# Stacked queries and keys of a two-layer attention kernel: one piece per head dimension, three loads per half instead of six

## The chip, the cores and the metric

The kernel runs on one core of a Trainium2 chip. The metric is device time in microseconds of one execution, as the median over runs. The engines of the core are TensorE (PE; its weight loads are PEld), VectorE (DVE), ScalarE (ACT), GpSimd (POOL) and SyncE (SP), which here issues nearly all DMAs.

## The reference

A batch of 32 sequences of 128 tokens with 256 features goes through two layers, each with a cross attention to a context of the same shape and a feed-forward part. What matters here is the attention, 16 heads of 16 dimensions, in both layers:

```python
q = _split_heads(hidden_states_query @ Wq.T + bq)
k = _split_heads(hidden_states_key @ Wk.T + bk)
v = _split_heads(hidden_states_key @ Wv.T + bv)
scores = jnp.einsum('bhqd,bhkd->bhqk', q * scale, k)
scores = scores + ((1.0 - attention_mask) * -10000.0)[:, None, :, :]   # layer 0 only
probs = jax.nn.softmax(scores, axis=-1)
ctx = jnp.einsum('bhqk,bhkd->bhqd', probs, v)
...
x = x + _L0_xattn_ref(_layernorm(x), ctx_1024, mask, ...)
x = x + _L0_ffn_ref(_layernorm(x), ...)
x = x + _L1_xattn_ref(_layernorm(x), ctx_1024, ctx_1024, ...)
x = x + _L1_ffn_ref(_layernorm(x), ...)
```

`_L0_ffn_ref` has weights of sign times a mean; `_L1_ffn_ref` routes tokens to 8 experts.

## The kernel before

The 32 sequences go in 8 groups of 4 (GT = 512 tokens). A group passes layer 0 attention, feed-forward, layer 1 attention, and its expert part runs inside the next group's stages. The first two groups and the last are written out, the five between are a loop (`Fori`).

Queries and keys are needed in more than bfloat16's precision. The projection of a group (256 features x 512 tokens, as two chunks of 128 features) is evacuated by ScalarE into `pf` (L403 for keys, L420 for queries) and split into three bfloat16 parts: `part0` by ScalarE (L441), the rest by GpSimd and VectorE (L446 to L464). `scratch_store` (L494) writes each part to a scratch tensor in memory, 256 KB a part. `stack_load` (L505) reads them back so that a head's dimensions lie on partitions: the tiles `qs` and `ks` have 98 partitions, 6 slots of 16 dimensions and two rows for the row maximum, and 16 heads x 512 tokens beside each. The six slots hold parts 0,0,1,1,0,2 of the queries and 0,1,0,1,2,0 of the keys, so that one product over 96 rows sums the six cross terms. A load fills one slot for one half of the tokens (256 of 512, two sequences): 16 partitions, 16 heads each, pieces of 256 bfloat16 (512 bytes), 128 KB in all. A half of a stack is six such loads, a stage has two halves of keys and two of queries, 24 loads.

An attention stage has 8 units (4 sequences x 2 halves of the heads). `max_scores` (L520) makes the scores of a unit for the row maximum; it waits ahead of a sequence's first unit for the half of both stacks that holds it, so units 0 to 3 need the first half and unit 4 is the first to need the second. The maximum is transposed and placed as two rows of `qs` by small DMAs (L794); the shifted scores (L609), the exponential (L765) and the products with the values (L625) follow. VectorE takes the row maxima (L689). Six units of `max_scores` run ahead.

The order on SyncE's queue, which issues all of this, is written out by hand:

```python
def body(g, last):
    attention_sync(sp, 0, g)
    store_k(1, g)
    load_k(1, g)
    if not last:
        ... c_raw, xa, mask_raw of group g + 1
    ... expert weights
    store_k(0, g + 1)
    store_q(sp, 1, g)
    load_q(1, g)
    attention_sync(sp, 1, g)
    if not last:
        for hf_ in range(2):
            load_k(0, g + 1, (hf_,))
            load_q(0, g + 1, (hf_,))
```

`c_raw` (L1305) is the next group's context, which ScalarE splits at L388 ahead of its evacuations of the feed-forward part (L886). Layer 0's attention begins on TensorE with a branch: it reads a flag that says whether the mask hides anything, and runs one of two versions of the stage; with these inputs the one without mask.

Of the kernel before, what the change touches and what calls it, by code (L numbers as in the profile page):

```python
# [13 lines left out]
P = 128  # L14
# [20 lines left out]
EARLY = 3  # L35
QK_SCALE = float(HD) ** -0.5

Q_PART = (0, 0, 1, 1, 0, 2)
K_PART = (0, 1, 0, 1, 2, 0)
WQ, WK, WV, WO = (0, 3), (1, 4), (2, 5), 6  # L40


def build(nc, x, ctxT, mask, wT, bq, bk, bv, bo, w1, w1T, b1, w2T, b2, rwT, rb, e1, e2, out):
# [9 lines left out]
    with ctx:  # L53
        def sb(name, shape, dt=F32):
            return ctx.enter_context(nc.sbuf_tensor(name, shape, dt))
# [42 lines left out]
        c_hi = sb("c_hi", [P, KC, GT], F32R)  # L98
        c_lo = sb("c_lo", [P, KC, GT], F32R)
        pf = sb("pf", [P, KC, GT])  # L100
        parts = sb("parts", [P, 3, KC, GT], BF16)
        v_sb = sb("v_sb", [P, 2, GB, NH, HD + 1])

        qs = sb("qs", [SR + 2, NH, GT], BF16)
        ks = sb("ks", [SR + 2, NH, GT], BF16)
        mask_raw = sb("mask_raw", [P, GB, P])
        mbias = sb("mbias", [P, GB, P])
        mparts = sb("mparts", [P, 3, GB, P], BF16)
# [285 lines left out]
        def k_scalar(act, l, g):  # L394
            p = key_split(l, g)
            first_bank = 0 if l == 0 else 2
            if l == 0:
                act.wait_ge(s_flo, count(IC * g))
            for n in range(KC):
                act.wait_ge(s_kvmm, 6 * (2 * g + l) + n + 1)  # L400

                act.wait_ge(s_pl, count(pool_splits(g) - 2) if l == 0 else pool_splits(g))
                act.activation(pf[:, n, :], ps[:, first_bank + n, :], ACT.Identity,  # L403
                               bias=bk_sb[:, l, n:n + 1]).then_inc(s_pev, 1)

        def q_scalar(act, l, g):
            p = query_split(l, g)
            for n in range(KC):
                act.wait_ge(s_qmm, KC * (2 * g + l) + n + 1)

                if l == 1:
                    last = isinstance(g, int) and g == NG - 1
                    act.wait_ge(s_pl, pool_splits(g) + (1 if last else 2))
                elif not (isinstance(g, int) and g == 0):
                    act.wait_ge(s_plq, g)
                else:
                    act.wait_ge(s_pl, 1)
                if l == 1:
                    act.wait_ge(s_flo, IC * (g + 1))
                act.activation(pf[:, n, :], ps[:, n, :], ACT.Identity,  # L420
                               bias=bq_sb[:, l, n:n + 1], scale=QK_SCALE).then_inc(s_pev, 1)

        def q_tensor(pe, l, g, t):
# [11 lines left out]
                mm.then_inc(s_qmm, 1)  # L435


        def part0_scalar(act, p):
            act.wait_ge(s_pev, KC * (p + 1))
            act.wait_ge(s_scr, 48 * p)  # L440
            act.activation(parts[:, 0], pf[:], ACT.Copy).then_inc(s_ph, 1)  # L441

        def part1_vector(dve, p, n):

            dve.wait_ge(s_pr, n + 1)
            dve.tensor_copy(parts[:, 1], pf[:]).then_inc(s_pm, 1)  # L446

        def query_split_vector(dve, g):

            p = query_split(1, g)  # L450
            dve.wait_ge(s_ph, p + 1)
            dve.tensor_tensor(pf[:], pf[:], parts[:, 0], ALU.subtract).then_inc(s_prq, 1)
            dve.wait_ge(s_prq, g + 1)
            dve.tensor_copy(parts[:, 1], pf[:]).then_inc(s_pm, 1)
            dve.wait_ge(s_pm, p + 1)
            dve.tensor_tensor(parts[:, 2], pf[:], parts[:, 1], ALU.subtract).then_inc(s_plq, 1)

        def rest_pool(pool, p):
            pool.wait_ge(s_ph, p + 1)
            pool.tensor_tensor(pf[:], pf[:], parts[:, 0], ALU.subtract).then_inc(s_pr, 1)  # L460

        def part2_pool(pool, p):
            pool.wait_ge(s_pm, p + 1)
            pool.tensor_tensor(parts[:, 2], pf[:], parts[:, 1], ALU.subtract).then_inc(s_pl, 1)  # L464

        def v_vector(dve, l, g, batches):
            v = 2 * g + l
# [28 lines left out]
        def stack_load(sp, dst, scr, part_of, s, p, v, halves=(0, 1)):  # L496

            for hf_ in halves:
                if hf_ == 0:
                    sp.wait_ge(s_scr, 48 * (p + 1))  # L500
                cols = slice(hf_ * GT // 2, (hf_ + 1) * GT // 2)

                sp.wait_ge(s_stmm, count(NU * (v - 1) + NU // 2 * (hf_ + 1)))
                for j, part in enumerate(part_of):
                    sp.dma_start(dst[j * HD:(j + 1) * HD, :, cols],  # L505
                                 scr[part].rearrange("(h d) n -> d h n", d=HD)[:, :, cols]).then_inc(s[hf_], 16)


        def max_scores(pe, v, b, u, masked):

            j = NU * v + 2 * b + u
            if u == 0:
                pe.wait_ge(s_qs[b // 2], 16 * NT * (v + 1))
                pe.wait_ge(s_ks[b // 2], 16 * NT * (v + 1))
            rows = slice(b * P, (b + 1) * P)
            for n in range(UH):
                h = UH * u + n
                if n % 4 == 0:
                    pe.wait_ge(s_max, count(2 * j + n // 4 - 1))
                mm = pe.matmul(ps[:, n // 4, (n % 4) * P:(n % 4 + 1) * P], qs[0:SR, h, rows], ks[0:SR, h, rows],  # L520
                               start=(n % 4 == 0), stop=True, skip_group_check=True)
# [52 lines left out]
        def attention_products(pe, l, g, masked):  # L574
# [16 lines left out]
            def shifted_scores(n):  # L591
                b, u = divmod(n, 2)
                j = NU * v + n
                pe.wait_ge(s_mrow[b % 2], 32 * (2 * v + b // 2 + 1))
                pe.wait_ge(s_exp, count(j - 1))
                if n == 0 and l == 0:
                    pe.wait_ge(s_pev, KC * (key_split(1, g) + 1))
                elif n == 1 and l == 0:
                    pe.wait_ge(s_vev, GB * (v + 2))
                elif n == 0 and g_is_later(g):  # L600
                    pe.wait_ge(s_mhlo, IC * g)
                elif n == 0:
# [186 lines left out]
        def attention_sync(sp, l, g):  # L789
            v = 2 * g + l  # L790
            for b in range(GB):
                sp.wait_ge(s_mtc, GB * v + b + 1)
                for k in range(2):
                    sp.dma_start(qs[SR + k:SR + k + 1, :, b * P:(b + 1) * P],  # L794
                                 mrow[k * NH:(k + 1) * NH, b % 2, :]).then_inc(s_mrow[b % 2], 16)
                if l == 0 and b == AHEAD // 2 - 1 and g_is_later(g):
                    expert_sync(sp, g - 1, range(RING))
# [463 lines left out]
        def _(sp):  # L1261
# [81 lines left out]
        def _(pool):  # L1343
# [437 lines left out]
```

## Time and profile before

| | |
|---|---|
| median of 3 runs | 1209.47 us |
| lowest, highest | 1205.37, 1215.79 us |
| span of the profiled execution, first to last instruction | 1209.0 us |
| TensorE busy | 887.2 us (73%), granted clock 0.872 on average |
| VectorE, ScalarE, GpSimd busy | 675.5 (56%), 419.5 (35%), 373.1 us (31%) |
| DMA | 115.08 MB in 179381 packets, mean 95 GB/s |

The span is that of the one execution which the profiler recorded; what that execution took outside its span isn't recorded, and the median of the timed runs lies 0.5 us above the span. No engine is busy throughout. Matmuls are pipelined, so their busy time is not time at their peak. "Issue" as a releaser is time in which an engine waited for nothing that the profile shows.

### The profile page before, as it was taken

Reading aid. Unit: us, or ns where it says so; the run is one execution under the profiler, and the core shown is the slowest. Engines: PE = TensorE matmul, PEld = TensorE weight load, DVE = VectorE, ACT = ScalarE, POOL = GpSimd, SP = SyncE. Lnnn points to the kernel's source line nnn. Section 1 sums busy time; section 2 is a strip of 40 time slices with the busy share of each in tenths; the row PEclk is TensorE's granted clock in tenths of the full one; section 3 lists DMA queues with packets and bytes.
Section 4 is the critical chain, followed back from the end, with each engine's and each line's share of the span. In section 5 each row is a group of like instructions: output and inputs, shape, how many; then the busy total and the mean of one; then the engine's idle time right before and its main releaser. Section 6 shows DMA issues by size and latency. Waiting matters only on the chain.

```text
span 1209.0 us, 21393 instructions
## 1 busy us (share of the span) xinstructions
PE 887.2 (73%) x7624; PEld 713.5 (59%) x7624; DVE 675.5 (56%) x1378; ACT 419.5 (35%) x594; POOL 373.1 (31%) x288
## 2 busy tenths in 40 slices
PE   5177586897768884788748888488783888769587
PEld 4166365676556763577635766357663676657466
DVE  5166645576455852557526576267653566557462
ACT  3153241542424432334314443144340443434242
POOL 4421321434114340243302443024330443224111
PEclk9699786898988988889879898689997988989889
DMA  7961675815847159362594545754555716756431
GB/s 226 126 115 50 97 98 92 147 36 79 108 105 132 53 81 124 78 116 67 80 110 93 100 83 81 93 104 99 94 82 73 142 60 96 96 117 88 69 82 36
DMA packets 179381, 115.08 MB, mean 95 GB/s; under 512 B 15440, under 2 KB 175952, under 8 KB 179280
## 3 DMA queue, kind: packets, MB, share of 16 engines
q1 hardware_dynamic: 178128, 109.38, 54.6%
q0 software_dynamic: 1152, 4.19, 1.2%
q8 instruction: 82, 1.34, 0.6%
q14 instruction: 19, 0.16, 0.1%
HBM read 83.12 MB, written 29.36 MB: 93 GB/s over the span
## 4 chain that ended last, share of the span: by engine, by line
PE 30%; DMA 21%; DVE 19%; issue 15%; SPq 12%; POOL 2%; ACT 2%; DVEq 0%; ACTq 0%; POOLq 0%
DMA qs<-q_scr 11%; SPq L505 7%; PE ps L863 6%; PE ps L1070 5%; PE ps L349 5%; DMA c_raw<-ctxT 5%; DVE mneg L689 5%; PE ps L520 4%; PE ps L850 4%; DMA q_scr<-parts 3%; DVE xn L314 3%; SPq L794 2%; PE ps L625 2%; DVE stats L303 2%; PE ps L609 2%
## 5 line engine op out<-in xcount | busy, mean ns | idle before, releaser
L689 DVE TENSOR_REDUCE mneg<-ps 128x4 f32<-128x512 f32 x256 | 162.8, 685 | 208.3 <-PE ps L520 207.8
L520 PE MATMUL ps<-ks,qs 96*128 96x128 bf16 x1024 | 105.2, 253 | 173.2 <-issue 105.3
L520 PEld LDWEIGHTS ps<-ks,qs 96*128 96x128 bf16 x1024 | 72.3, 113 | 200.5 <-issue 124.5
L765 ACT ACTIVATE prob<-ps 128x1024 f32<-128x1024 f32 x128 | 131.0, 1024 | 96.3 <-PE ps L609 94.4
L1044 POOL TENSOR_TENSOR ew_lo<-ew_raw,ew_hi 128x512 fp32r<-128x512 f32 x64 | 92.0, 1438 | 174.8 <-ACT ew_hi L1039 174.6
L758 ACT ACTIVATE mrow<-ps 32x128 bf16<-32x128 bf16 x64 | 17.0, 266 | 312.1 <-PE ps L589 311.9
L464 POOL TENSOR_TENSOR parts<-pf,parts 128x1024 bf16<-128x1024 f32 x24 | 51.4, 2140 | 237.8 <-DVE parts L446 237.8
L609 PE MATMUL ps<-qs,ks 98*128 98x128 bf16 x1024 | 85.9, 231 | 19.5 <-DMA qs<-mrow 12.8
L625 PE MATMUL ps<-prob,v_sb 128*17 128x128 f32 x2048 | 88.8, 296 | 14.5 <-DVE pvs L703 14.5
L609 PEld LDWEIGHTS ps<-qs,ks 98*128 98x128 bf16 x1024 | 66.8, 104 | 32.4 <-issue 16.4
L899 DVE CAST h_hi<-pf 128x512 fp32r<-128x512 f32 x64 | 44.8, 700 | 61.0 <-ACT pf L886 61.0
L886 ACT ACTIVATE pf<-ps,b_sb,alpha 128x512 f32<-128x512 f32 x64 | 48.9, 776 | 60.7 <-PE ps L850 37.5
L625 PEld LDWEIGHTS ps<-prob,v_sb 128*17 128x17 f32 x2048 | 49.2, 102 | 34.1 <-ACT prob L765 18.6
L708 DVE RECIPROCAL rsum<-ps 128x16 f32<-128x16 f32 x64 | 16.5, 258 | 90.6 <-PE ps L571 90.6
L1085 DVE SCALAR_TENSOR_TENSOR h_lo<-ps,h_hi 128x512 fp32r<-128x512 f32 x64 | 42.9, 679 | 41.7 <-ACT h_hi L1081 41.6
L1081 ACT ACTIVATE h_hi<-ps 128x512 fp32r<-128x512 f32 x64 | 38.2, 596 | 70.9 <-PE ps L349 70.1
L335 PE MATMUL ps<-ident,xn 128*128 128x128 f32 x200 | 41.3, 317 | 27.7 <-DVE xn L314 26.9
L460 POOL TENSOR_TENSOR pf<-pf,parts 128x1024 f32<-128x1024 f32 x24 | 51.1, 2130 | 32.6 <-ACT parts L441 32.5
L349 PE MATMUL ps<-xm_hi,ew_hi 128*128 128x512 f32 x128 | 57.3, 447 | 5.1 <-issue 2.6
L703 DVE COPY pvs<-ps 128x512 f32<-128x512 f32 x64 | 44.1, 689 | 27.1 <-PE ps L625 27.1
L850 PE MATMUL ps<-xT_hi,sign 128*128 128x512 f32 x128 | 43.0, 429 | 20.9 <-ACT pf L886 20.2
L901 DVE TENSOR_TENSOR h_lo<-pf,h_hi 128x512 fp32r<-128x512 f32 x64 | 53.1, 830 | 2.2
(153 smaller groups left out, 2080.2 us busy)
## 6 DMA issues: line engine op xcount, KB each, us to landing
ks<-k_scr SPq DMA_DIRECT2D x192, 128.0 KB, 7.0
qs<-q_scr SPq DMA_DIRECT2D x192, 128.0 KB, 8.3
ew_raw<-e SPq DMA_DIRECT2D x128, 128.0 KB, 2.8
k_scr<-parts SPq DMA_DIRECT2D x48, 256.0 KB, 2.4
q_scr<-parts SPq DMA_DIRECT2D x48, 256.0 KB, 2.2
c_raw<-ctxT SPq DMA_DIRECT2D x8, 512.0 KB, 10.5
xa<-x SPq DMA_DIRECT2D x8, 512.0 KB, 12.0
out<-xr POOLq DMA_DIRECT2D x7, 512.0 KB, 10.1
```

Of the source, the lines that this page charges most:

```text
L349: mm = pe.matmul(dst, l, r, start=(k == 0), stop=(k == len(terms) - 1))
L505: sp.dma_start(dst[j * HD:(j + 1) * HD, :, cols], scr[part].rearrange("(h d) n -> d h n", d=HD)[:, :, cols]).then_inc(s[hf_], 16)
L520: mm = pe.matmul(ps[:, n // 4, (n % 4) * P:(n % 4 + 1) * P], qs[0:SR, h, rows], ks[0:SR, h, rows], start=(n % 4 == 0), stop=True, skip_gro ...
L609: mm = pe.matmul(ps[:, 2 + 2 * u + k // 4, (k % 4) * P:(k % 4 + 1) * P], ks[:, h, rows], qs[:, h, rows], start=(k % 4 == 0), stop=True, sk ...
L625: mm = pe.matmul(ps[q:q + HD + 1, 6, (h // 4) * P:(h // 4 + 1) * P], v_sb[:, l, b, h, :], prob[:, u, k * P:(k + 1) * P], start=True, stop= ...
L689: dve.tensor_reduce(mneg[:, b % 2, u * UH + 4 * a:u * UH + 4 * (a + 1)], ps[:, a, :].rearrange("p (h k) -> p h k", k=P), AX.X, ALU.max, ne ...
L765: act.activation(prob[:, u, :], ps[:, 2 + 2 * u:4 + 2 * u, :], ACT.Exp).then_inc(s_exp, 1)
L850: mm = pe.matmul(ps[:, i % 2, :], sign1[:, c, i * P:(i + 1) * P], m[:, c, :], start=(m is xT_hi and c == 0), stop=(m is xT_lo and c == KC ...
L863: mm = pe.matmul(ps[:, 2 + b // 2, (b % 2) * D:(b % 2 + 1) * D], m[:, i % 3, b * P:(b + 1) * P], sign2[:, i, :], start=(i == 0 and m is h_ ...
L901: dve.tensor_tensor(h_lo[:, i % 3, :], hf[:, i % 2, :], h_hi[:, i % 3, :].bitcast(F32), ALU.subtract).then_inc(s_flo, 1)
L1044: pool.tensor_tensor(ew_lo[:, i % RING, :], ew_raw[:, i % RING, :], ew_hi[:, i % RING, :].bitcast(F32), ALU.subtract).then_inc(s_ewlo, 1)
L1070: mm = pe.matmul(ps[:, 4 + b // 2, (b % 2) * D:(b % 2 + 1) * D], m[:, i % 3, b * P:(b + 1) * P], w[:, r, D:2 * D], start=(i == 0 and k == ...
```

## The change

The features of queries and keys are reordered on the host (columns of Wq and Wk, and their biases), so that a chunk of 128 features holds, for each of the 16 dimensions, 8 of the heads. `pf` and `parts` are laid out by token half, and the scratch tensors as [half, part, dimension, head, token], so that all heads of a dimension are one piece of 16 x 256 bfloat16 = 8 KB. `qs` and `ks` become [98, half, head, 256]. A half of a stack is then three loads: 48, 32 and 16 partitions. The slots' order changes with them: keys hold parts 0,1,2,0,1,0, read as runs of consecutive parts; queries hold 0,0,0,1,1,2, where the source is read three times, twice and once by a repeated leading dimension. The six pairs of parts are the same. The elementwise operations on `pf` and `parts` are written flat, with the same counts.

```diff
-Q_PART = (0, 0, 1, 1, 0, 2)
-K_PART = (0, 1, 0, 1, 2, 0)
+HALF = GT // 2
+Q_RUNS = ((0, 0, 1, 3), (3, 1, 1, 2), (5, 2, 1, 1))
+K_RUNS = ((0, 0, 3, 1), (3, 0, 2, 1), (5, 0, 1, 1))
...
-        parts = sb("parts", [P, 3, KC, GT], BF16)
+        parts = sb("parts", [P, 3, 2, KC, HALF], BF16)
-        qs = sb("qs", [SR + 2, NH, GT], BF16)
-        ks = sb("ks", [SR + 2, NH, GT], BF16)
+        qs = sb("qs", [SR + 2, 2, NH, HALF], BF16)
+        ks = sb("ks", [SR + 2, 2, NH, HALF], BF16)
+        pf_half = pf[:].rearrange("p c n -> p (c n)").rearrange("p (f c n) -> p f c n", f=2, c=KC)
+        pf_flat = pf[:].rearrange("p c n -> p (c n)")
...
-        k_scr = [nc.dram_tensor(f"k_scr{l}", [3, D, GT], BF16).ap() for l in range(2)]
-        q_scr = [nc.dram_tensor(f"q_scr{l}", [3, D, GT], BF16).ap() for l in range(2)]
+        k_scr = [nc.dram_tensor(f"k_scr{l}", [2, 3, HD, NH, HALF], BF16).ap() for l in range(2)]
+        q_scr = [nc.dram_tensor(f"q_scr{l}", [2, 3, HD, NH, HALF], BF16).ap() for l in range(2)]
...
-                act.activation(pf[:, n, :], ps[:, n, :], ACT.Identity,
+                act.activation(pf_half[:, :, n, :], ps[:, n, :].rearrange("p (f n) -> p f n", f=2), ACT.Identity,
                                bias=bq_sb[:, l, n:n + 1], scale=QK_SCALE).then_inc(s_pev, 1)
...
-                sp.dma_start(scr[t].rearrange("(c p) n -> p c n", p=P), parts[:, t]).then_inc(s_scr, 16)
+                sp.dma_start(scr[:, t].rearrange("f d (h c) n -> (d h) f (c n)", c=KC),
+                             parts[:, t].rearrange("p f c n -> p f (c n)")).then_inc(s_scr, 16)
...
-                for j, part in enumerate(part_of):
-                    sp.dma_start(dst[j * HD:(j + 1) * HD, :, cols],
-                                 scr[part].rearrange("(h d) n -> d h n", d=HD)[:, :, cols]).then_inc(s[hf_], 16)
+                for slot, first, parts_, times in runs:
+                    src = scr[hf_, first:first + parts_].rearrange("t d h n -> (t d) (h n)")
+                    if times > 1:
+                        src = src.unsqueeze(0).broadcast_to([times, HD, NH * HALF])
+                    sp.dma_start(dst[slot * HD:(slot + parts_ * times) * HD, hf_].rearrange("p h n -> p (h n)"),
+                                 src).then_inc(s[hf_], 16)
...
-                pe.wait_ge(s_qs[b // 2], 16 * NT * (v + 1))
-                pe.wait_ge(s_ks[b // 2], 16 * NT * (v + 1))
-            rows = slice(b * P, (b + 1) * P)
+                pe.wait_ge(s_qs[b // 2], 16 * len(Q_RUNS) * (v + 1))
+                pe.wait_ge(s_ks[b // 2], 16 * len(K_RUNS) * (v + 1))
+            rows = slice(b % 2 * P, (b % 2 + 1) * P)
...
+    heads = np.arange(D).reshape(P // HD, KC, HD).transpose(1, 2, 0).reshape(-1)
...
-        "wT": np.stack([a[l + w].T for l in layers for w in ("Wq", "Wk", "Wv")] + [a["L1_xattn_Wo"].T]),
+        "wT": np.stack([(a[l + w] if w == "Wv" else a[l + w][heads]).T for l in layers for w in ("Wq", "Wk", "Wv")]
+                       + [a["L1_xattn_Wo"].T]),
```

The memsets of the two rows of ones in `ks` and the placing of the maximum's rows in `qs` follow the new layout at the same sizes.

## Rows read from the trace of the kernel before

**Rows 1.** The profile page's part 4, the chain that ended last: by engine, by line.

```profile
PE 30%; DMA 21%; DVE 19%; issue 15%; SPq 12%; POOL 2%; ACT 2%; DVEq 0%; ACTq 0%; POOLq 0%
...
DMA qs<-q_scr 11%; SPq L505 7%; PE ps L863 6%; PE ps L1070 5%; PE ps L349 5%; DMA c_raw<-ctxT 5%; DVE mneg L689 5%; PE ps L520 4%; PE ps L850 4%; DMA q_scr<-parts 3%; DVE xn L314 3%; SPq L794 2%; PE ps L625 2%; DVE stats L303 2%; PE ps L609
```

**Rows 2.** The view of waits: engine and line, releaser, total us, times, longest.

```profile
PE ps L520 <- issue: 105.3, 8, 17.8
...
PE ps L520 <- DMA qs<-q_scr: 47.1, 9, 24.5
...
ACT c_hi L388 <- DMA c_raw<-ctxT: 24.6, 7, 7.3
...
PE ps L850 <- ACT pf L886: 20.2, 8, 6.4
```

**Rows 3.** SyncE's timeline, stack loads: start, us, engine, line, count.

```profile
45.67 5.72 SPq L505 DMA_DIRECT2D qs<-q_scr  x12
...
134.26 5.72 SPq L505 DMA_DIRECT2D qs<-q_scr  x12
...
163.24 2.99 SPq L505 DMA_DIRECT2D ks<-k_scr  x6
...
717.38 5.72 SPq L505 DMA_DIRECT2D qs<-q_scr  x12
...
747.58 2.86 SPq L505 DMA_DIRECT2D ks<-k_scr  x6
...
753.50 7.43 SPq L505 DMA_DIRECT2D ks<-k_scr  x6
```

**Rows 4.** TensorE's timeline, first scores and unit 4 of some stages; idle before in brackets.

```profile
61.91 0.62 PE L520 MATMUL ps<-ks,qs 96*128 96x128 bf16 x8
...
149.81 0.50 PE L520 MATMUL ps<-ks,qs 96*128 96x128 bf16 x3 [0.45 <-DMA qs<-q_scr]
...
186.92 1.01 PE L520 MATMUL ps<-ks,qs 96*128 96x128 bf16 x8 [9.19 <-issue]
...
726.25 0.62 PE L520 MATMUL ps<-ks,qs 96*128 96x128 bf16 x8 [2.35 <-DMA qs<-q_scr]
...
734.72 0.40 PE L520 MATMUL ps<-ks,qs 96*128 96x128 bf16 x4 [0.56 <-DVE mneg L689]
...
780.31 1.03 PE L520 MATMUL ps<-ks,qs 96*128 96x128 bf16 x8 [17.76 <-issue]
...
787.81 0.62 PE L520 MATMUL ps<-ks,qs 96*128 96x128 bf16 x8
```

**Rows 5.** Line L505, all 384 stack loads: issue to landing.

```profile
DMA to landing us min/median/max: 3.0/7.8/12.1
```

**Rows 6.** The DMA view of 765:770, 794.5:796, 16:20 and 743:744, in this order.

```profile
DMA packets 1230, 0.61 MB, mean 121 GB/s; under 512 B 76, under 2 KB 1229, under 8 KB 1229
...
q1 hardware_dynamic: 1229, 0.59, 117.6%
...
q1 hardware_dynamic: 368, 0.21, 50.4%
...
DMA packets 1141, 1.54 MB, mean 384 GB/s; under 512 B 37, under 2 KB 1005, under 8 KB 1141
...
DMA packets 351, 0.34 MB, mean 343 GB/s; under 512 B 16, under 2 KB 351, under 8 KB 351
```

**Rows 7.** The DMA view of 774:776, instruction queue: packets, MB, share.

```profile
q8 instruction: 2, 0.03, 16.4%
```

**Rows 8.** The timeline around a context load, SyncE then ScalarE.

```profile
805.79 5.72 SPq L505 DMA_DIRECT2D ks<-k_scr  x12
...
811.77 0.40 SPq L1305 DMA_DIRECT2D c_raw<-ctxT  x1
...
822.03 1.06 ACT L388 ACTIVATE c_hi<-c_raw 128x1024 fp32r<-128x1024 f32 x1 [2.05 <-DMA c_raw<-ctxT]
```

**Rows 9.** Busy time by stretch: PE, PEld, DVE, ACT, POOL, PEclk, DMA, GB/s.

```profile
728.00:731.00 3.00, 2.97 (x16) 2.95 (x16) 2.73 (x6) 0.00 (x0) 0.01 (x1) 0.52 1.16 110
```

More of the change, by code:

```diff
@@ L402, in k_scalar @@
                 act.wait_ge(s_pl, count(pool_splits(g) - 2) if l == 0 else pool_splits(g))
-                act.activation(pf[:, n, :], ps[:, first_bank + n, :], ACT.Identity,
+                act.activation(pf_half[:, :, n, :], ps[:, first_bank + n, :].rearrange("p (f n) -> p f n", f=2), ACT.Identity,
                                bias=bk_sb[:, l, n:n + 1]).then_inc(s_pev, 1)
@@ L435, in q_tensor, with part @@
                 mm.then_inc(s_qmm, 1)
+        def part(k):
+            return parts[:, k].rearrange("p f c n -> p (f c n)")
         def part0_scalar(act, p):
@@ L440, in part0_scalar @@
             act.wait_ge(s_scr, 48 * p)
-            act.activation(parts[:, 0], pf[:], ACT.Copy).then_inc(s_ph, 1)
+            act.activation(part(0), pf_flat, ACT.Copy).then_inc(s_ph, 1)
         def part1_vector(dve, p, n):
             dve.wait_ge(s_pr, n + 1)
-            dve.tensor_copy(parts[:, 1], pf[:]).then_inc(s_pm, 1)
+            dve.tensor_copy(part(1), pf_flat).then_inc(s_pm, 1)
         def query_split_vector(dve, g):
@@ L451, in query_split_vector @@
             dve.wait_ge(s_ph, p + 1)
-            dve.tensor_tensor(pf[:], pf[:], parts[:, 0], ALU.subtract).then_inc(s_prq, 1)
+            dve.tensor_tensor(pf_flat, pf_flat, part(0), ALU.subtract).then_inc(s_prq, 1)
             dve.wait_ge(s_prq, g + 1)
-            dve.tensor_copy(parts[:, 1], pf[:]).then_inc(s_pm, 1)
+            dve.tensor_copy(part(1), pf_flat).then_inc(s_pm, 1)
             dve.wait_ge(s_pm, p + 1)
-            dve.tensor_tensor(parts[:, 2], pf[:], parts[:, 1], ALU.subtract).then_inc(s_plq, 1)
+            dve.tensor_tensor(part(2), pf_flat, part(1), ALU.subtract).then_inc(s_plq, 1)
         def rest_pool(pool, p):
             pool.wait_ge(s_ph, p + 1)
-            pool.tensor_tensor(pf[:], pf[:], parts[:, 0], ALU.subtract).then_inc(s_pr, 1)
+            pool.tensor_tensor(pf_flat, pf_flat, part(0), ALU.subtract).then_inc(s_pr, 1)
         def part2_pool(pool, p):
             pool.wait_ge(s_pm, p + 1)
-            pool.tensor_tensor(parts[:, 2], pf[:], parts[:, 1], ALU.subtract).then_inc(s_pl, 1)
+            pool.tensor_tensor(part(2), pf_flat, part(1), ALU.subtract).then_inc(s_pl, 1)
         def v_vector(dve, l, g, batches):
@@ L493, in scratch_store, with stack_load @@
                 sp.wait_ge(ready, n)
-                sp.dma_start(scr[t].rearrange("(c p) n -> p c n", p=P), parts[:, t]).then_inc(s_scr, 16)
-        def stack_load(sp, dst, scr, part_of, s, p, v, halves=(0, 1)):
+                sp.dma_start(scr[:, t].rearrange("f d (h c) n -> (d h) f (c n)", c=KC),
+                             parts[:, t].rearrange("p f c n -> p f (c n)")).then_inc(s_scr, 16)
+        def stack_load(sp, dst, scr, runs, s, p, v, halves=(0, 1)):
             for hf_ in halves:
@@ L500, in stack_load @@
                     sp.wait_ge(s_scr, 48 * (p + 1))
-                cols = slice(hf_ * GT // 2, (hf_ + 1) * GT // 2)
                 sp.wait_ge(s_stmm, count(NU * (v - 1) + NU // 2 * (hf_ + 1)))
-                for j, part in enumerate(part_of):
-                    sp.dma_start(dst[j * HD:(j + 1) * HD, :, cols],
-                                 scr[part].rearrange("(h d) n -> d h n", d=HD)[:, :, cols]).then_inc(s[hf_], 16)
+                for slot, first, parts_, times in runs:
[4 more added lines that the diff above has]
+                                 src).then_inc(s[hf_], 16)
         def max_scores(pe, v, b, u, masked):
@@ L519, in max_scores @@
                     pe.wait_ge(s_max, count(2 * j + n // 4 - 1))
-                mm = pe.matmul(ps[:, n // 4, (n % 4) * P:(n % 4 + 1) * P], qs[0:SR, h, rows], ks[0:SR, h, rows],
+                mm = pe.matmul(ps[:, n // 4, (n % 4) * P:(n % 4 + 1) * P], qs[0:SR, b // 2, h, rows],
+                               ks[0:SR, b // 2, h, rows],
                                start=(n % 4 == 0), stop=True, skip_group_check=True)
@@ L605, in shifted_scores @@
                     pe.wait_ge(s_macc, GB * g)
-                rows = slice(b * P, (b + 1) * P)
+                rows = slice(b % 2 * P, (b % 2 + 1) * P)
                 for k in range(UH):
@@ L609, in shifted_scores @@
                     mm = pe.matmul(ps[:, 2 + 2 * u + k // 4, (k % 4) * P:(k % 4 + 1) * P],
-                                   ks[:, h, rows], qs[:, h, rows],
+                                   ks[:, b // 2, h, rows], qs[:, b // 2, h, rows],
                                    start=(k % 4 == 0), stop=True, skip_group_check=True)
@@ L793, in attention_sync @@
                 for k in range(2):
-                    sp.dma_start(qs[SR + k:SR + k + 1, :, b * P:(b + 1) * P],
+                    sp.dma_start(qs[SR + k:SR + k + 1, b // 2, :, b % 2 * P:(b % 2 + 1) * P],
                                  mrow[k * NH:(k + 1) * NH, b % 2, :]).then_inc(s_mrow[b % 2], 16)
@@ L1293, in load_k @@
             def load_k(l, g, halves=(0, 1)):
-                stack_load(sp, ks, k_scr[l], K_PART, s_ks, key_split(l, g), 2 * g + l, halves)
+                stack_load(sp, ks, k_scr[l], K_RUNS, s_ks, key_split(l, g), 2 * g + l, halves)
             def load_q(l, g, halves=(0, 1)):
-                stack_load(sp, qs, q_scr[l], Q_PART, s_qs, query_split(l, g), 2 * g + l, halves)
+                stack_load(sp, qs, q_scr[l], Q_RUNS, s_qs, query_split(l, g), 2 * g + l, halves)
             def body(g, last):
@@ L1355, in _ @@
             pool.wait_ge(s_const, CONSTS - 1)
-            pool.memset(ks[SR:SR + 2, NH // 2:, :], 1.0).then_inc(s_const, 1)
+            pool.memset(ks[SR:SR + 2, 1], 1.0).then_inc(s_const, 1)
             pool.wait_ge(s_const, CONSTS)
@@ L1512, in _ @@
         def _(dve):
-            dve.memset(ks[SR:SR + 2, 0:NH // 2, :], 1.0).then_inc(s_ones, 1)
+            dve.memset(ks[SR:SR + 2, 0], 1.0).then_inc(s_ones, 1)
             raw_a = ew_raw[:].rearrange("p r (c d) -> p r c d", d=D)
@@ L1758 @@
         "mask": a["mask_BxSxS2_ff1"],
-        "wT": np.stack([a[l + w].T for l in layers for w in ("Wq", "Wk", "Wv")] + [a["L1_xattn_Wo"].T]),
-        "bq": by_feature([a[l + "bq"] for l in layers]),
-        "bk": by_feature([a[l + "bk"] for l in layers]),
+        "wT": np.stack([(a[l + w] if w == "Wv" else a[l + w][heads]).T for l in layers for w in ("Wq", "Wk", "Wv")]
+                       + [a["L1_xattn_Wo"].T]),
+        "bq": by_feature([a[l + "bq"][heads] for l in layers]),
+        "bk": by_feature([a[l + "bk"][heads] for l in layers]),
         "bv": np.stack([a[l + "bv"] for l in layers]),
```

## The prediction

> **What bounds the kernel now.** I read the chain of work that ended last first. By engine, DMA holds 21% of it, the engine's own "issue" time 15% and SyncE's queue (SPq) 12%; by line, the query stack load (qs<-q_scr) leads with 11% and the issuing of stack loads (L505) follows with 7% [rows 1]. So no engine bounds the span as a whole; the 16 attention stages (8 groups, 2 layers) each begin with a wait for their stacked queries and keys. The waits say the same from TensorE's side: L520, the first product that reads the stacks, waited 47.1 us for qs<-q_scr (24.5 of it once, at the start) and 105.3 us in 8 places for "issue" [rows 2]. The same view has ScalarE waiting 24.6 us in 7 places for the context load c_raw, and TensorE 20.2 us for what ScalarE evacuates next (L886) [rows 2].
>
> Then one group in order of time. Layer 1: SyncE issues the 12 query loads from 717.38 to 723.1; TensorE starts its first scores at 726.25 after 2.35 us idle, and unit 4, the first that needs the second half of the tokens, at 734.72 [rows 3, 4]. Layer 0 of the next group: key half, query half, key half, query half, 24 loads from 747.58 on; the first six take 2.86 us to issue and the third six 7.43, so the queue is full by then [rows 3]. TensorE starts at 780.31 after 17.76 us of "issue"; unit 4 follows 7.5 us later, at 787.81 [rows 4].
>
> How fast do these loads run? Between 765 and 770 us the DMA engines are full, 117.6% of 16, and move 121 GB/s [rows 6]. 117.6% of 5 us on 16 engines is 94.1 us for 1229 packets, 77 ns each at about 512 B. It isn't the packet's size: at 794.5 to 796 us, where expert weights go to 128 partitions, 368 packets of much the same size take 50.4% of 24 us, 33 ns each [rows 6]. What the slow ones have in common is that each load writes 16 partitions only. So I take 120 GB/s as what one stretch of 16 partitions accepts: a 128 KB load takes 1.1 us of transfer, a half stack of six 6.6 us. Loads to 128 partitions with large packets reach 384 GB/s, 24 GB/s per engine, and the stores of 1 KB packets 343 GB/s, 21.4 per engine [rows 6].
>
> **The change part by part.** *Host reorder, flat splits, memsets.* The projection's columns come in another order at the same count; pf, parts and the stores keep their element counts and 1 KB pieces; ScalarE writes two pieces of 256 instead of one of 512. Score products read 128 adjacent columns as before. I cost all of it at nothing; 32 evacuations with 0.05 us more each would be 1.6 us.
>
> *Issue.* 384 stack loads become 192. A load costs SyncE 0.45 to 0.5 us (5.72 us for 12) [rows 3], so a half saves 1.4 us. The landing follows the transfer, not the issue, so the gain is inside what follows.
>
> *Key loads.* One load fills 48 partitions, one 32, one 16, each row 8 KB in one piece, and all three have 48, 32 or 16 rows leading on both sides, which 16 engines share evenly. If each stretch of 16 partitions takes its 120 GB/s on its own, each load takes 1.1 us, a half 3.3 us. Bounds: 2.0 us (786 KB at 384 GB/s) and 6.6 us (no change). I take 3.3, as the 384 GB/s row shows that stretches do add up.
>
> *Query loads.* They are different: the source leads with a repeat of 3 or 2 (the same 16 rows read again), the destination with 48 or 32 partitions. No load of before leads with a count that isn't a multiple of 16, so the trace doesn't show how it is shared. Bounds: all 16 engines, 3.3 us per half as for keys; or an even cut of both sides along the leading count, one engine per copy: 3 engines, then 2. Then an engine moves 16 rows of 8 KB, 131 KB, at 21.4 to 24 GB/s [rows 6]; I take 23, 5.7 us. The low engines would carry both loads, 11.4 us, and a row of the third, 0.35: 11.8 us per half, 23.5 for both, where before it was 6.6 and 13.2. I take this end: a transfer has to be cut into equal shares on both sides, and 3 against 48 can be cut in 3.
>
> The Trainium skill (DMA: Bandwidth & Descriptors, "Why a DMA increments its semaphore by 16 and not by 1" and "Rules for kernel authors") says just that: the engine count is the largest up to 16 that divides both sides' slowest dimension, and "a leading zero-stride broadcast of c copies" confines the whole DMA to at most c engines. No row of before shows it; by it the sum is the one below, and without it rival 1.
>
> The skill's page SBUF — State Buffer ("Door 1: The DMA port swizzle") adds that partitions 32 apart share a port. The rows agree as far as they go, with 121 GB/s into 16 partitions against 384 into 128 [rows 6]; by that rule the copies at rows 0 and 32 would get in each other's way and a half end some 3 us later.
>
> *Layer 1, seven groups.* Loads issued at 717.4, plus 2 us to the first bytes (the quickest of the 384 stack loads lands 3.0 us after its issue [rows 5], of which 1.1 is transfer), plus 23.5: the second half is there at 742.9. Unit 4 ran at 734.7, so it is 8.2 us late: 7 x 8.2 = 57.4. What is queued behind it in TensorE's order (unit 5, the shifted scores, products with values) all moves with it. In group 0 the loads were issued at 134.26 and unit 4 ran at 149.81 with a 0.45 us wait for the load [rows 3, 4]: 159.8 now, +10.0. At the start, issued at 45.67, unit 4 at 61.91 [rows 3, 4]: 71.2 now, +9.3.
>
> *Layer 0, seven groups.* Issue at 747.6, bytes from 749.6, two key halves 6.6 and two query halves 23.5: the end is at 779.7, where unit 4 ran at 787.8. So data alone would allow 8.1 us of gain; TensorE's 17.8 us gap decides. In it lie instruction packets (queue 8), two of them between 774 and 776, just as the stack loads have drained [rows 7]. Layer 0 starts with a branch on the mask flag, and in groups 3 to 6 also with the loop's jump back. If the code waits behind the data in the DMA engines, 13 of 16 free engines should let it through earlier. The gap was 17.5, 16.2, 17.8 and 17.2 us at the loop's turns and 9.2, 10.6 and 8.8 at the other three; with 8.0 ahead of layer 1 of group 0 they are the 105.3 of the waits, 17.8 the longest [rows 2, 4]. I take half of the 8.1: 4 x 4 = -16. At the other three, unit 4 and the new end of the loads meet within 1 us (for group 1, 163.24 + 2 + 30.1 = 195.3 against 186.92 + 7.5 = 194.4 [rows 3, 4]): +1.6 together.
>
> *Context load.* c_raw is issued at 811.77 behind twelve key loads issued from 805.79, and ScalarE starts on it at 822.03, after idling 2.05 [rows 8]. With key halves of 3.3 us it comes 6.6 us earlier, more than any wait but the longest (7.3). That ends the 24.6 us; TensorE's 20.2 bounds what reaches the end [rows 2]. I take -18.
>
> *Clock.* After such a wait the granted clock is 0.52 between 728 and 731 us, that is 1.2 GHz in place of 2.4, when TensorE had been idle for 2.35 us [rows 4, 9]. The second wait, ahead of unit 4, adds such a stretch: about 1 us x 8 = +8.
>
> **Sum**: 57.4 + 10.0 + 9.3 - 16 + 1.6 - 18 + 8 = +52.3 on a span of 1209.0 us: 1261.3. The median of the three runs, 1209.47, lies 0.5 above the span: 1262 us.
>
> **Rivals.**
> 1. *The query loads are spread over all 16 engines.* For it: every load of before uses all of them, and the key loads have the same sizes. Then a half is 3.3 us, layer 1 loses its 22.6 us of waits (47.1 less 24.5), the start gains 7, c_raw 18; the layer 0 gaps lose between 0 and 4 x 8 + 3 x 3 = 41. Total -48 to -89, 1120 to 1162. Against it: only the shape of the source.
> 2. *Confined, but the savings cover it.* The forecast's mechanism at 24 GB/s per engine (unit 4 of layer 1 only 7.3 late), the full 8.1 at the loop's turns, all 24.6 for c_raw and nothing for the clock: 51 + 9 + 8 - 32 - 25 = +11, 1220. At 25 GB/s it is 44 + 8 + 7 - 32 - 3 - 25 = -1, 1208; with margins 1197 to 1221. Against it: the loop's gap would have to shrink by half, and the rows stop at 24.
> 3. *It doesn't do what it says: spread over 16 engines, but 8 KB rows flow no faster*, since the limit is the memory that is read rather than the partitions. Then only the issue time and the full queue go: -5 to -20, 1190 to 1205. Against it: the 384 GB/s [rows 6].
>
> Rival 1 is the one on the other side of no change. The point from which it decides: with a query half under 7.7 us both halves are in by 734.7 and unit 4 of layer 1 finds its data.
>
> **How the numbers follow.** Forecast's own case, loads confined and not covered: 0.67, between 1221 and 1340; its upper part is 7 us per copy, halves of some 14 us, which puts the second half of each query load 5 us later still. Rival 2: 0.10; rival 1: 0.17; rival 3: 0.05; 0.01 for a loss of another kind. The range 1190 to 1325 leaves out rival 1 and the top of my own case, 2 in 10. About 1% is what a measurement of this kernel can tell from no change (its three runs span 0.9%). Slower by over 1%: 0.68; within 1%: 0.13 (rival 2, part of 3); faster: 0.19.
>
> **What would show it.** Right: query loads with landing times near 7, 12 and 12 us while DMA's busy share stays near 2 or 3 of 16 during them; a new wait of 6 to 10 us ahead of unit 4 in layer 1; key loads landing within 4 to 5 us; c_hi's wait gone; a layer 0 gap of about 13 us at the loop's turns. Wrong: query loads landing as fast as key loads, with all 16 engines busy (rival 1); or a granted clock, an issue time or a store that changes where I cost nothing. What would upset the size is the rate of one engine on 8 KB rows, which stands in 16 places, and the layer 0 gap, whose cause the trace of before doesn't prove.

## The result and the profile after

The changed kernel takes 1271.24 us (median of 4 runs, 1269.05 to 1272.65) against 1211.99 us for the kernel before (4 runs); the ratio is 1.0491, with a 95% interval of [1.0455, 1.0527]. It is slower, as forecast, 9 us beyond the forecast's 1262 and inside its range of 1190 to 1325. The profiled execution spans 1271.0 us where that of before spanned 1209.0.

The chain of the changed kernel, by engine and by line, as in [rows 1]:

```profile
DMA 39%; PE 31%; DVE 13%; SPq 8%; issue 5%; POOL 2%; ACT 2%; DVEq 0%; ACTq 0%; POOLq 0%
DMA qs<-q_scr 31%; PE ps L876 5%; PE ps L355 5%; SPq L517 5%; PE ps L863 4%; PE ps L638 4%; DMA c_raw<-ctxT 4%; PE ps L622 4%; PE ps L1083 3%; PE ps L532 3%; DVE xn L320 2%; DMA q_scr<-parts 2%; PE ps L584 1%; DVE stats L309 1%; DMA k_scr<-
```

The query stack load went from 11% of the chain to 31%; "issue" fell from 15% to 5% and SyncE's queue from 12% to 8%. The view of waits answers to [rows 2] (L520 is now L532, L388 is L394, L850 is L863):

```profile
PE ps L532 <- DMA qs<-q_scr: 209.8, 30, 29.5
PE ps L532 <- issue: 23.7, 2, 16.1
ACT c_hi L394 <- DMA c_raw<-ctxT: 10.6, 5, 3.2
PE ps L863 <- ACT pf L899: 9.4, 8, 2.3
```

TensorE waits 162.7 us more for the queries, in 30 places in place of 9: ahead of unit 0 and again ahead of unit 4 in nearly every stage. It waits 81.6 us less for "issue". ScalarE's wait for the context fell by 14.0 us.

SyncE's timeline in the same group as in [rows 3], then TensorE's first scores and unit 4 of both stages, as in [rows 4]:

```profile
750.66 3.84 SPq L517 DMA_DIRECT2D qs<-q_scr  x6
...
790.15 1.33 SPq L517 DMA_DIRECT2D ks<-k_scr  x3
...
795.23 2.59 SPq L517 DMA_DIRECT2D ks<-k_scr  x3
```

```profile
767.50 1.03 PE L532 MATMUL ps<-ks,qs 96*128 96x128 bf16 x8 [10.27 <-DMA qs<-q_scr]
...
777.75 0.62 PE L532 MATMUL ps<-ks,qs 96*128 96x128 bf16 x8 [1.47 <-DMA qs<-q_scr]
...
813.25 1.03 PE L532 MATMUL ps<-ks,qs 96*128 96x128 bf16 x8 [7.97 <-DMA qs<-q_scr]
...
826.42 1.03 PE L532 MATMUL ps<-ks,qs 96*128 96x128 bf16 x8 [5.52 <-DMA qs<-q_scr]
```

Layer 1: unit 0 runs 16.8 us after the first query load is issued (750.66 to 767.50), where it was 8.9 (717.38 to 726.25); unit 4 at 27.1 us, where it was 17.3. Layer 0, counted from the first key load: unit 0 at 23.1 us where it was 32.7, unit 4 at 36.3 where it was 40.2. The stretch from this layer 1 load to the next layer 0 query load grew from 33.23 to 40.99 us, the one from there to the next layer 1 load shrank from 112.99 to 109.05.

Now the DMA view of two 4 us stretches within these query loads, 757 to 761 and 761 to 765 us (packets, MB, GB/s; then the queue's packets, MB and share of 16 engines), to be held against [rows 6]:

```profile
DMA packets 30, 0.24 MB, mean 59 GB/s; under 512 B 1, under 2 KB 1, under 8 KB 1
q1 hardware_dynamic: 30, 0.24, 20.0%
...
DMA packets 40, 0.29 MB, mean 72 GB/s; under 512 B 5, under 2 KB 5, under 8 KB 5
q1 hardware_dynamic: 40, 0.29, 18.1%
```

20.0% and 18.1% of 16 are 3.2 and 2.9 engines. In the second stretch 35 packets of 8 KB take 18.1% of 64 us, 0.33 us each, 25 GB/s per engine; in the first 29 of them take 12.8 us, 0.44 us each. So about three engines are at work, and at times each is slower than it can be. The experiments part the two.

TensorE's wait is not where the forecast had put it. It had named a new wait of 6 to 10 us ahead of unit 4 in layer 1; the wait ahead of unit 4 is 1.47 us here, and the one ahead of unit 0 grew from 2.35 to 10.27 us. Unit 0 is 7.9 us late already, and unit 4 another 1.9.

Where the 62 us of the span arise can be read from the issue time of each layer 1 query load. Before it is 134.26, 281.62, 423.55, 570.42, 717.38, 863.60, 1010.84 and 1137.44; after, 141.15, 300.83, 450.32, 601.22, 750.66, 900.70, 1050.65 and 1190.74. The delay grows by 6.9, 12.3, 7.6, 4.0, 2.5, 3.8, 2.7 and 13.5 us from one to the next, and by 8.7 in the last stage. The loop's turns cost little, as their layer 0 gives back; the intervals outside the loop, above all the last full one, in which no further context is loaded, cost two to four times as much.

### The profile page after: what moved, and what is told of

Read it like the earlier page. It is cut to its first block, busy times and chain, and to the rows that moved or that the text cites. A ratio compares the mean times of both kernels' runs of the same rounds, so it can differ in the third digit from the quotient of the medians.

```text
span 1271.0 us, 21201 instructions
## 1 busy us (share of the span) xinstructions
PE 903.2 (71%) x7624; PEld 729.3 (57%) x7624; DVE 682.9 (54%) x1378; ACT 419.7 (33%) x594; POOL 374.8 (29%) x288
## 4 chain that ended last, share of the span: by engine, by line
DMA 39%; PE 31%; DVE 13%; SPq 8%; issue 5%; POOL 2%; ACT 2%; DVEq 0%; ACTq 0%; POOLq 0%
DMA qs<-q_scr 31%; PE ps L876 5%; PE ps L355 5%; SPq L517 5%; PE ps L863 4%; PE ps L638 4%; DMA c_raw<-ctxT 4%; PE ps L622 4%; PE ps L1083 3%; PE ps L532 3%; DVE xn L320 2%; DMA q_scr<-parts 2%; PE ps L584 1%; DVE stats L309 1%; DMA k_scr<-parts 1%
## 5 line engine op out<-in xcount | busy, mean ns | idle before, releaser
L532 PE MATMUL ps<-ks,qs 96*128 96x128 bf16 x1024 | 117.6, 278 | 241.7 <-DMA qs<-q_scr 209.8
L532 PEld LDWEIGHTS ps<-ks,qs 96*128 96x128 bf16 x1024 | 84.4, 126 | 267.9 <-issue 138.7
L622 PE MATMUL ps<-qs,ks 98*128 98x128 bf16 x1024 | 93.0, 244 | 13.0 <-DMA qs<-mrow 6.8
L622 PEld LDWEIGHTS ps<-qs,ks 98*128 98x128 bf16 x1024 | 73.3, 110 | 26.1 <-issue 16.3
L912 DVE CAST h_hi<-pf 128x512 fp32r<-128x512 f32 x64 | 48.6, 759 | 42.6 <-ACT pf L899 42.6
L638 PEld LDWEIGHTS ps<-prob,v_sb 128*17 128x17 f32 x2048 | 49.4, 103 | 33.7 <-ACT prob L778 17.3
L341 PE MATMUL ps<-ident,xn 128*128 128x128 f32 x200 | 40.1, 307 | 27.5 <-DVE xn L320 26.7
L355 PE MATMUL ps<-xm_hi,ew_hi 128*128 128x512 f32 x128 | 55.6, 435 | 5.1 <-issue 2.6
L1382 POOL DMA_DIRECT2D out<-xr x7 | 5.7, 821 | 158.7 <-DVE xr L977 158.7
L355 PE MATMUL ps<-xm_lo,ew_hi 128*128 128x512 f32 x128 | 51.9, 406 | 0.0
```

Of the source, the lines that this page charges most:

```text
L355: mm = pe.matmul(dst, l, r, start=(k == 0), stop=(k == len(terms) - 1))
L638: mm = pe.matmul(ps[q:q + HD + 1, 6, (h // 4) * P:(h // 4 + 1) * P], v_sb[:, l, b, h, :], prob[:, u, k * P:(k + 1) * P], start=True, stop= ...
```

## The experiments

Eight kernels ran, in two groups of four, each group beside new runs of the kernel before (7 each): their median was 1210.58 us in the first group (e_ports, e_q6, e_inner, e_before_nomask) and 1213.93 us in the second (the other four). Differences across groups are therefore good to some 3 us.

### The copies' places: e_ports

```diff
-Q_RUNS = ((0, 0, 1, 3), (3, 1, 1, 2), (5, 2, 1, 1))
-K_RUNS = ((0, 0, 3, 1), (3, 0, 2, 1), (5, 0, 1, 1))
+Q_RUNS = ((3, 0, 1, 3), (0, 1, 1, 2), (2, 2, 1, 1))
+K_RUNS = ((3, 0, 3, 1), (0, 0, 2, 1), (2, 0, 1, 1))
```

> The changed kernel with its slots in another order: the triple query load fills partitions 48 to 95, the double one 0 to 31, the single one 32 to 47, keys alike. Still one engine per copy. In the changed kernel the first half of a layer 1 query stack was there 16.8 us after the issue of its first load and unit 4 ran 27.1 us after it, where 11.8 and 23.5 us of transfer after 2 us had been forecast. Theory A, the three copies of the triple load get in each other's way because copies 0 and 2 lie 32 partitions apart: here no two copies do, so the first half comes 13 to 14.5 us after issue, unit 4 at 24.5 to 26, and the time falls by 20 to 40 us against the changed kernel's 1271 (about 1240). Theory B, one engine is simply slower on 8 KB rows than taken: nothing changes, 1268 to 1274.

Measured: 1227.61 us, ratio to before 1.0161 [1.0072, 1.025], 44 us faster than the changed kernel and still slower than before. Its load is issued at 722.10; TensorE's timeline and the DMA view of 729 to 733 us, while the three copies come in:

```profile
736.49 1.03 PE L532 MATMUL ps<-ks,qs 96*128 96x128 bf16 x8 [7.83 <-DMA qs<-q_scr]
...
746.56 0.62 PE L532 MATMUL ps<-ks,qs 96*128 96x128 bf16 x8 [1.29 <-DMA qs<-q_scr]
```

```profile
DMA packets 42, 0.31 MB, mean 78 GB/s; under 512 B 4, under 2 KB 4, under 8 KB 4
q1 hardware_dynamic: 42, 0.31, 18.9%
```

Unit 0 comes 14.4 us after the issue in place of 16.8, unit 4 24.5 in place of 27.1: both theory A's numbers. In the stretch shown, 38 packets of 8 KB take 12.1 us, 0.32 us each, where the copies of the changed kernel took 0.44. So copies that go to partitions 0 to 15 and 32 to 47 at the same time hinder each other. The Trainium skill (SBUF — State Buffer, "Door 1: The DMA port swizzle") has these two stretches on the same ports; the runs agree. It isn't the distance of 32 as such, as the prediction and the expectation put it: in this run the first and third copies go to 48 and 80, which lie 32 apart too, and they don't hinder each other. The time moved by 44 us rather than 20 to 40. TensorE's waits at L532, for queries and for "issue" together, fell by 34.7 us (from 209.8 + 23.7 to 155.3 + 43.5), and ScalarE's wait for c_raw from 10.6 to 5.3 us, as the keys' slots moved as well; the run doesn't part keys from queries. Theory B falls.

### Query loads without a repeat: e_q6

```diff
-Q_RUNS = ((0, 0, 1, 3), (3, 1, 1, 2), (5, 2, 1, 1))
+Q_RUNS = ((0, 0, 1, 1), (1, 0, 1, 1), (2, 0, 1, 1), (3, 1, 1, 1), (4, 1, 1, 1), (5, 2, 1, 1))
```

> The changed layout with three key loads per half, but the queries' repeats issued as single loads: six per half, each 16 rows of 8 KB, no repeated leading dimension. Theory A, the loss is the confinement of the repeated loads to 3 and 2 engines: the queries go back to about 1.1 us per load, 6.6 per half, while the keys keep their gain; 1160 to 1195, faster than before. Theory B, it is the 8 KB rows or the new layout in memory that is slow: it stays above 1240.

Measured: 1153.9 us, ratio 0.9541 [0.946, 0.9621], below the expected 1160 by 6. Its query loads are issued from 676.86; TensorE, and the busy time from 678 to 690 us (PE, PEld, DVE, ACT, POOL, granted clock, DMA share, GB/s):

```profile
685.41 0.62 PE L532 MATMUL ps<-ks,qs 96*128 96x128 bf16 x8 [2.02 <-DMA qs<-q_scr]
```

```profile
678.00:690.00 12.00, 9.21 (x61) 8.00 (x60) 4.67 (x9) 3.35 (x5) 3.42 (x2) 0.87 0.96 122
```

More loads, each with the same rows as its slot had, and 117 us less. Unit 0 comes 8.5 us after the issue; before the change it was 8.9. The rate is 122 GB/s with pieces of 8 KB, where the kernel before had 121 with pieces of 512 bytes [rows 6]: loads into 16 partitions each ran no faster with the larger pieces.

### The repeat inside: e_inner

```diff
-                    src = scr[hf_, first:first + parts_].rearrange("t d h n -> (t d) (h n)")
+                    src = scr[hf_, first:first + parts_].rearrange("t d h n -> d t (h n)")
                     if times > 1:
-                        src = src.unsqueeze(0).broadcast_to([times, HD, NH * HALF])
+                        src = src.broadcast_to([HD, times, NH * HALF])
```

> The same three loads per half for queries and keys, but with the repeat inside: the source is walked as dimension, then copy (16 leading, a zero step of 3 or 2 second), so partition 3d+t of the stack holds copy or part t of dimension d. Both sides lead with a multiple of 16. Theory A (the share of engines is taken from the leading count): all 16 engines take part, a half of either stack needs 3.3 us, layer 1 finds its data, 1120 to 1175. Theory B, a source that is read repeatedly is slow wherever the repeat stands: like the changed kernel, 1250 or more. Theory C, spread but no faster than 120 GB/s: 1185 to 1205.

Measured: 1136.18 us, ratio 0.9389 [0.9296, 0.9483], within theory A's range. The same bytes in the same number of loads as the changed kernel, and 135 us less: neither the repeated reading nor the load's size is the cost. What differs is which count leads and, with it, that the copies alternate from one partition to the next in place of lying in blocks of 16 (the keys' parts too), so the 135 us also hold what the blocks on 0 to 15 and 32 to 47 lost to each other. Loads issued at 664.72, TensorE and the stretch from 667 to 671 us:

```profile
672.08 0.62 PE L532 MATMUL ps<-ks,qs 96*128 96x128 bf16 x8 [0.82 <-DMA qs<-q_scr]
```

```profile
667.00:671.00 4.00, 4.00 (x25) 3.39 (x23) 0.69 (x1) 2.17 (x3) 2.20 (x2) 1.00 1.01 170
```

All 16 engines busy and 170 GB/s, where the changed kernel had three at 59 to 72. The 3.3 us per half that were expected need 238 GB/s; 170 makes it 4.6.

### The masked version left out: e_before_nomask

On the kernel before, the masked arm of layer 0's attention is taken out (the computation lacks the mask, which hides nothing in these inputs):

```diff
-            with pe.If(flag > 0):
-                attention_products(pe, l, g, True)
-                pe.nop()
-            with pe.Else():
+            with pe.If(flag < 1):
                 attention_products(pe, l, g, False)
                 pe.nop()
```

> The kernel before, with the masked version of layer 0's attention left out of TensorE's program, and the other one placed behind a test that falls through (with these inputs the mask hides nothing, so the result is that of before; with another mask it wouldn't be). The flag is still read. Theory A, the 9 to 18 us which TensorE idles ahead of layer 0 are in good part the jump past the masked version, whose code comes behind the queued stack loads: the gaps shrink by 3 to 8 us each, 1170 to 1200. Theory B, the gap is the reading of the flag and the loop's jump alone: 1204 to 1212, no change.

Measured: 1172.42 us, ratio 0.9687 [0.9603, 0.9771]; 38 us less, theory A. The first scores of the group that [rows 4] shows, and the waits:

```profile
754.86 1.03 PE L520 MATMUL ps<-ks,qs 96*128 96x128 bf16 x8 [10.46 <-issue]
```

```profile
PE ps L520 <- issue: 51.6, 5, 11.6
PE ps L520 <- DMA qs<-q_scr: 72.2, 14, 23.7
```

The gaps ahead of layer 0 went from 17.5, 16.2, 17.8 and 17.2 us to 11.1, 10.7, 10.5 and 11.6 at the loop's turns, and from 9.2, 10.6 and 8.8 to 2.7, 1.0 and 1.0 elsewhere. So 5.5 to 9.6 us of each gap was the jump over the masked code. What is left at the loop's turns and not elsewhere, about 9 us, I put down to the loop's jump back; no run took it out.

### The layout alone, and the keys alone: e_qk6 and e_k6

e_qk6 has six single loads per half for keys and queries; e_k6 has them for the keys only.

```diff
-K_RUNS = ((0, 0, 3, 1), (3, 0, 2, 1), (5, 0, 1, 1))
+K_RUNS = ((0, 0, 1, 1), (1, 1, 1, 1), (2, 2, 1, 1), (3, 0, 1, 1), (4, 1, 1, 1), (5, 0, 1, 1))
```

> The changed layout alone: keys and queries as six single loads per half of 16 rows of 8 KB, no repeats. Theory A, what limits a stack load is the 16 partitions that it writes (120 GB/s), not the size of its pieces: the transfer is that of before and the time 1190 to 1212. Theory B, pieces of 8 KB are what made the keys faster: like the run with six query loads and three key loads, 1150 to 1165.

> The changed kernel with its keys as six single loads per half, the queries' repeated loads as they are. Theory A, the wider key loads gain what two runs so far suggest (context load 14 us, layer 0 starts some us each): this one is 20 to 45 us slower than the changed kernel's 1271, 1290 to 1315. Theory B, the keys' loads hide behind the confined query loads on the lowest engines: within 8 us of 1271.

Measured: e_qk6 1199.88 us, ratio 0.9896 [0.9856, 0.9936]; e_k6 1313.67 us, ratio 1.082 [1.0776, 1.0865]. Both are theory A. ScalarE's wait for the context, first in e_qk6 and then in e_k6:

```profile
ACT c_hi L394 <- DMA c_raw<-ctxT: 21.3, 6, 6.8
```

```profile
ACT c_hi L394 <- DMA c_raw<-ctxT: 25.2, 6, 6.4
```

Six single key loads bring it back to 21 to 25 us. Four kernels with the same layout now form a square; they were measured in three groups, whose kernel before took 1211.99 (the changed kernel's), 1210.58 (e_q6's) and 1213.93 us:

| | queries single | queries repeated |
|---|---|---|
| keys single | 1199.88 | 1313.67 |
| keys in three loads | 1153.90 | 1271.24 |

The repeated query loads cost 114 us over the one row and 117 over the other; the three key loads gain 42 and 46. The layout itself gains about 14 us against the 1213.93 of its own group. Together: -14 - 46 + 117 = +57, measured +59. The parts hardly interact.

### Both corrections, and the branch turned round: e_inner_ports and e_inner_ports_swap

e_inner_ports is e_inner with the slots' order of e_ports. e_inner_ports_swap turns layer 0's branch round in it:

```diff
-            with pe.If(flag > 0):
-                attention_products(pe, l, g, True)
-                pe.nop()
-            with pe.Else():
+            with pe.If(flag < 1):
                 attention_products(pe, l, g, False)
                 pe.nop()
+            with pe.Else():
+                attention_products(pe, l, g, True)
+                pe.nop()
```

> The run with the repeat inside (1136), its slots in the order that helped the changed kernel by 44 us: triple loads on partitions 48 to 95, double ones on 0 to 31, single ones on 32 to 47. Theory A, partitions 32 apart share a way in, so a triple load on 0 to 47 has to bring two thirds of its bytes in through a third of the ways: a half stack needs 3.3 us in place of the 4.4 measured for keys; 3 to 12 us faster, 1124 to 1133. Theory B, with 16 engines at work that order doesn't matter: 1133 to 1140.

> As the run before it, and layer 0's branch turned round: the version without mask stands first and is entered without a jump, the masked one stands behind as the other arm; the computation is the full one. Theory A, the jump past the masked version is what cost the kernel before 38 us in all when that version was left out; here, with the loads drained sooner, 20 to 40 us: 1090 to 1115. Theory B, the jump over the masked version at the stage's end costs as much as the one at its start did: 1124 to 1135.

Measured: e_inner_ports 1098.55 us, ratio 0.9044 [0.9012, 0.9077]; e_inner_ports_swap 1109.9 us, ratio 0.9139 [0.9104, 0.9173]. The order of the slots was worth 38 us with all engines at work, not 3 to 12: theory A in kind, mis-sized by me. In e_inner_ports the stretch from 649 to 652 us, while queries come in, and the waits:

```profile
649.00:652.00 3.00, 3.00 (x20) 2.70 (x20) 0.69 (x1) 1.80 (x3) 1.72 (x2) 1.00 1.08 208
```

```profile
PE ps L532 <- issue: 55.4, 8, 10.1
PE ps L532 <- DMA qs<-q_scr: 24.1, 3, 17.6
ACT c_hi L394 <- DMA c_raw<-ctxT: 3.0, 1, 3.0
PE ps L355 <- issue: 2.6, 2, 1.4
```

208 GB/s against 170. The same waits in e_inner were:

```profile
PE ps L532 <- issue: 77.0, 8, 13.8
PE ps L532 <- DMA qs<-q_scr: 30.1, 8, 18.8
ACT c_hi L394 <- DMA c_raw<-ctxT: 11.9, 4, 3.8
```

"Issue", nearly all of it ahead of layer 0, is 21.6 us less, ScalarE's wait for c_raw 8.9 and TensorE's for the queries 6.0. I had counted the transfers alone and not that the gap ahead of layer 0 shrinks with them.

The branch turned round lost 11 us against e_inner_ports. Its waits for "issue":

```profile
PE ps L355 <- issue: 36.2, 8, 6.1
...
PE ps L532 <- issue: 26.7, 5, 5.7
...
PE ps L584 <- issue: 13.9, 2, 7.3
```

The gap ahead of the first scores halves (55.4 to 26.7 us). At L355 and L584, behind the stage's end, where the unmasked arm now jumps over the masked one, stand 50.1 us, of which e_inner_ports had 2.6. The 1109.9 us lie inside theory A's 1090 to 1115, but only because the run that it builds on was itself 26 us faster than expected: theory A's gain of 20 to 40 us did not come. It is theory B's mechanism, and worse by 11 us than the even trade that it forecast. I read it so: ahead of the stage the jump shares its time with the loads, behind it nothing covers it; that part is argued, not shown.

## Why the prediction was right, and where its sizes were off

**Confined query loads.** The step held: about three engines are at work in the query loads, and with the repeat moved inside (e_inner) all 16 are. The Trainium skill's rule (DMA: Bandwidth & Descriptors, "Rules for kernel authors") gives the same: at most as many engines as copies. The forecast had 11.8 us per half and 23.5 for both; measured, less 2 us to the first bytes, 14.8 and 25.1. The engine's rate was not the fault: unhindered it moves 8 KB in 0.32 to 0.33 us, 25 GB/s where I took 23. What the sum lacked was the copies that hinder each other, which I had named beside it, at some 3 us a half, and left out; e_ports takes off 2.4 us at unit 0 and 2.6 at unit 4. Unit 4 of layer 1 was 9.8 us late rather than 8.2, in seven groups 69 us rather than 57.4; at the start it ran 27.9 us after the issue rather than 25.5. The sum looked at unit 4 alone; most of the delay arose at unit 0, and with a wait of only 1.3 to 1.6 us ahead of unit 4 in the loop, the forecast's sign of 6 to 10 us there did not appear. Over the whole kernel the query loads cost 114 to 117 us; my terms for them, 57.4 + 10.0 + 9.3 + 1.6 and 8 for the clock, make 86.

**Key loads and context.** 3.3 us per half was too low a time, as three loads don't bring in three times as much: 178 GB/s in the changed kernel from 847 to 856 us is 4.4 us per half. ScalarE's wait fell by 14.0 and not by 24.6. So c_hi's wait was not gone, as the forecast's sign had it. Yet the keys in three loads gained 42 to 46 us where I had 34 (16 + 18): besides the context, layer 0 begins earlier.

**Layer 0.** The 4 us per loop turn came out as forecast (unit 4 at 36.3 in place of 40.2), but by other numbers, which is luck. I had expected a gap of 13 us with the data in at 32.1 us; the gap was 7.6 to 8.0 us, ended by data in three of four cases, and the second half came some 36 us after the issue. The gap shrank further than I had counted, and it did so with the confined loads, which leave most engines free: at the loop's turns, with the same three key loads, e_q6 (single query loads) has 12.1 to 15.2 us of "issue" there, e_ports (repeated ones, slots moved) 7.3 to 7.6. One turn of each, e_ports first:

```profile
781.67 1.03 PE L532 MATMUL ps<-ks,qs 96*128 96x128 bf16 x8 [7.42 <-issue]
...
736.93 1.03 PE L532 MATMUL ps<-ks,qs 96*128 96x128 bf16 x8 [15.22 <-issue]
```

But the 4 us did not come from there. In e_k6, whose query loads are just as confined and whose keys come in six loads, the gap is 11.6 to 11.9 us, ended by data, and unit 4 runs 38.8 to 39.3 us after the first key load, where the kernel before has 38.3 to 40.2 and the changed one 35.2 to 36.3. So the gain belongs to the keys' three loads. One turn of e_k6, the first key loads and unit 4:

```profile
816.22 2.71 SPq L517 DMA_DIRECT2D ks<-k_scr  x6
...
855.53 1.03 PE L532 MATMUL ps<-ks,qs 96*128 96x128 bf16 x8 [3.57 <-DMA qs<-q_scr]
```

At the three starts outside the loop (groups 1, 2 and 7) I had +1.6 us in all. Unit 4 came there 38.3, 35.7 and 35.9 us after the first key load in place of 35.4, 33.5 and 31.2: +9.8. In group 1 the 194.4 that I had worked out for unit 4 was 198.64, as a second wait of 3 us for "issue" lies between.

**Clock.** I had +8 us for a second slow stretch behind the wait ahead of unit 4. In layer 1 it did not come: there the first scores of unit 4 took 0.62 us, at a granted clock of 1.00 between 778 and 781 us. In layer 0 it did, with 1.03 us where before it was 0.62 (at 826.42 and 787.81), and a granted clock of 0.50 between 826 and 830 us. TensorE's busy time rose by 16 us in all (887.2 to 903.2) and its mean granted clock fell from 0.872 to 0.841; no run tells what that costs in time.

**Layout.** Costed at nothing, it gained 14 us (1% of the time; the interval of the ratio, 0.9856 to 0.9936, ends below 1). Half as many packets pass in e_qk6 (87222 against 179381) and SyncE's third six loads take 3.9 us to issue in place of 7.4, but no run parts these, and the cause stays open.

**Range and rivals.** The result lies in the range, which is wide: it also holds no change at all, so it says less than the three engines seen in the trace. Rival 1, query loads spread over all engines, is what e_inner is, with 4.6 us a half in place of 3.3; its 1120 to 1162 holds that run. It holds e_q6 too, which is another case, with single loads at 120 GB/s. That the errors of +31 (queries), -12 (keys) and -14 (layout) nearly cancel is luck rather than precision.

## What to carry to other kernels

Write a load's source so that the dimension which leads has a multiple of 16 on both sides; a repeat belongs inside, which cost nothing here and was worth 135 us, with what the blocks of copies had lost to each other. Look at how many DMA engines a load keeps busy and at the partitions that it fills at one time: 16 partitions took some 120 GB/s with pieces of 512 bytes and of 8 KB, and moving slots within the stack was worth 38 to 44 us. A stage that begins with a jump is worth a look when loads are queued ahead of it: here the gap shrank with the transfers and with the code left out, while turning the branch round only moved the jump.

## What the runs showed of the hardware

- A load whose source leads with a repeat of 3 or 2 kept about 3 of 16 DMA engines busy (18 to 20% of 16), each moving 8 KB in 0.33 us in one stretch and in 0.44 us in another.
- Loads into 16 partitions ran at 121 GB/s with 512-byte pieces and at 122 GB/s with 8 KB pieces. Loads into 48, 32 and 16 partitions ran at 170 GB/s, or 208 with the wide one on partitions 48 to 95.
- Three copies written at once to partitions 0 to 15, 16 to 31 and 32 to 47 took 0.44 us per 8 KB on average; to 48 to 63, 64 to 79 and 80 to 95 they took 0.32 us.
- Jumping over the masked version of a stage cost TensorE 5.5 to 9.6 us each time in the kernel before, where it came behind queued stack loads.
